# All stores of the rebuilt weights on one DMA queue

**Trace summary.** The page is one execution under the profiler, slowest core; times in us unless marked ns, Lnnn a source line. Parts: engine busy times, 40 slices in busy tenths (PEclk is TensorE's granted clock), DMA queues, the critical chain, the costliest instruction groups (busy, mean ns, idle before and its releaser), DMA issues.

```text
span 5222.5 us, 41718 instructions; the slowest of 8 cores (5197.2 to 5222.5 us)
## 1 busy us (share of the span) xinstructions
PE 2958.3 (57%) x12832; PEld 1172.2 (22%) x12832; DVE 1440.6 (28%) x1876; ACT 925.5 (18%) x1519; POOL 214.5 (4%) x312
## 2 busy tenths in 40 slices
PE   1222222222499996767682111111999995899996
PEld 0000000000244441111131000000444432344432
DVE  3333333334522223444306333333101002210002
ACT  2222222222100003333311212112000001100001
POOL 0000000000000000000000011100000000000000
PEclk9999999999999997777795555555999997899998
DMA  3444444444454331000054667776444344444344
GB/s 90 101 106 102 101 105 103 101 106 115 113 77 79 72 71 51 25 25 33 17 73 147 96 97 107 101 101 102 154 153 153 114 136 145 157 151 153 118 136 141
DMA packets 462375, 538.43 MB, mean 103 GB/s; under 512 B 156080, under 2 KB 371120, under 8 KB 451632
## 3 DMA queue, kind: packets, MB, share of 16 engines
q1 hardware_dynamic: 344272, 347.21, 22.3%
q0 software_dynamic: 87424, 104.63, 12.0%
q10 hardware_dynamic: 30464, 83.92, 8.4%
HBM read 405.40 MB, written 134.22 MB: 103 GB/s over the span
## 4 chain that ended last, share of the span: by engine, by line
PE 42%; DMA 19%; ACTq 15%; DVE 13%; issue 4%; ACT 3%; POOL 2%; DVEq 0%; SPq 0%; POOLq 0%
ACTq L160 15%; PE pq L689 10%; PE pgE L1081 9%; PE puE L1087 9%; PE pdE L1130 5%; DMA gct<-tau_gu 5%; DMA wdsb<-wbuf_d 5%; DMA dct<-tau_dn 4%; DVE gwo L442 3%; DMA di<-dct 3%; PE pav L226 2%; PE prow L222 2%; PE po L903 2%; PE psc L824 2%; DVE rs L859 2%
## 5 line engine op out<-in xcount | busy, mean ns | idle before, releaser
L421 PE MATMUL pguA<-Ug,atsb 16*128 16x512 bf16 x512 | 267.4, 598 | 990.8 <-DVE Ug L387 919.5
L1081 PE MATMUL pgE<-x2f,wgsb 128*128 128x512 bf16 x2048 | 778.9, 380 | 14.3 <-DMA wusb<-wbuf_u 14.3
L1087 PE MATMUL puE<-x2f,wusb 128*128 128x512 bf16 x2048 | 778.6, 380 | 0.0
L442 DVE CAST_PREDICATED gwo<-gm,pguA 128x512 bf16<-128x512 uint8 x512 | 353.8, 691 | 804.6 <-ACT gwo L437 763.2
L689 PE MATMUL pq<-x2T,wq 128*128 128x512 bf16 x2560 | 555.2, 380 | 12.4 <-DMA wq<-wqkvT 12.4
L550 PE MATMUL pdnA<-Ud,atsb 16*128 16x512 bf16 x256 | 133.7, 598 | 648.9 <-DVE Ud L519 614.1
L1130 PE MATMUL pdE<-actsb,wdsb 128*128 128x512 bf16 x2048 | 460.5, 381 | 59.3 <-DMA wdsb<-wbuf_d 58.5
L437 ACT CAST gwo<-pguB 128x512 bf16<-128x512 f32 x512 | 300.1, 586 | 938.0 <-issue 681.4
L421 PEld LDWEIGHTS pguA<-Ug,atsb 16*128 16x128 bf16 x512 | 56.6, 111 | 1194.5 <-issue 1194.5
L689 PEld LDWEIGHTS pq<-x2T,wq 128*128 128x128 bf16 x2560 | 250.7, 98 | 316.7 <-issue 16.8
L1102 DVE TENSOR_TENSOR actsb<-silsb,puE 128x512 bf16<-128x512 bf16 x128 | 88.1, 688 | 816.5 <-ACT silsb L1097 816.5
(11 more groups left out here) (80 smaller groups left out, 2155.4 us busy)
## 6 DMA issues: line engine op xcount, KB each, us to landing
wgsb<-wbuf_g SPq DMA_DIRECT2D x128, 512.0 KB, 3.6
wusb<-wbuf_u SPq DMA_DIRECT2D x128, 512.0 KB, 4.5
wdsb<-wbuf_d SPq DMA_DIRECT2D x128, 512.0 KB, 3.8
gi<-gct ACTq DMA_DIRECT2D x512, 64.0 KB
wbuf_g<-gwo SPq DMA_DIRECT2D x64, 512.0 KB, 6.0
wbuf_u<-gwo POOLq DMA_DIRECT2D x64, 512.0 KB, 3.1
wq<-wqkvT POOLq DMA_DIRECT2D x24, 1024.0 KB, 10.9
gm<-wgmask_gu ACTq DMA_DIRECT2D x64, 256.0 KB, 2.7
```

What stands on the lines that cost most here:

```text
L421: t.matmul(pp[:, :], at_sb[u_:u_ + 16, :], U[b][u_:u_ + 16, cc:cc + 512], start=True, stop=True, tile_position=(u_, 0)))
L442: v.copy_predicated(o_, m_, pp[:, :]))
L1081: t.matmul(pg[bi][:, :], wg[o % 4][:, h * 128:h * 128 + 128], x2f[:, h * 512:h * 512 + 512], start=(h == 0), stop=(h == 15)))
L1087: t.matmul(pu[bi][:, :], wu[o % 4][:, h * 128:h * 128 + 128], x2f[:, h * 512:h * 512 + 512], start=(h == 0), stop=(h == 15)))
```

**Timings so far.**

| | before |
|---|---|
| median time of 3 runs | 5229.72 us |
| time of the profiled execution | 5224.05 us |
| its span, slowest core | 5222.5 us |
| granted TensorE clock, mean | 0.865 |
| chain that ended last: DMA issues on ScalarE's queue (L160) | 15% |
| the same: landing of gct<-tau_gu / of dct<-tau_dn | 5% / 4% |
| down build, 2867 to 3600 us: DMA share / GB/s | 0.72 / 99 |
| down build: DVE busy / ACT busy | 240.05 us / 144.17 us of 733 |

**Reference program.**

```python
x = x + layernorm(attention(layernorm(x), w_qkv, b_qkv, w_out, b_out))   # 4 x 2048 x 2048, 16 heads, causal

# Catmull-Rom spline through about 130,156 control points, for 16.8 million weights
t = linspace(0, n_ctrl - 1, out_size * in_size)
i = clip(floor(t), 0, n_ctrl - 2); f = t - i
p0, p1, p2, p3 = cp[i - 1], cp[i], cp[i + 1], cp[i + 2]
w = 0.5 * (2*p1 + (p2 - p0)*f + (2*p0 - 5*p1 + 4*p2 - p3)*f**2 + (3*p1 - p0 - 3*p2 + p3)*f**3)

gate_w, up_w, down_w = three such splines    # 8192 x 2048, 8192 x 2048, 2048 x 8192
h = layernorm(x)
x = x + layernorm((silu(h @ gate_w.T) * (h @ up_w.T)) @ down_w.T)
```

**Change tried.** The stores of the rebuilt chunks were issued in turn by SP and by GpSimd. Now SP issues all of them. Their streams, buffers and the marks they wait for stay the same; the loads of taps and tau stay on GpSimd.

```diff
-                        stq = "Y" if cw % 2 == 0 else "G"
-                        sch.wait(stq, evmark[c * 8 + w * 4 + 3])
+                        sch.wait("Y", evmark[c * 8 + w * 4 + 3])
                         stok[cw] = sch.dma(
-                            stq, wb[:, c * GCH:(c + 1) * GCH],
+                            "Y", wb[:, c * GCH:(c + 1) * GCH],
                             WO[cw % 2][:, :],
                             f"ws{cw % 2}")
...
                     od = DCH // 64
-                    stq = "Y" if c % 2 == 0 else "G"
-                    sch.wait(stq, evmark[c * NCG + NCG - 1])
+                    sch.wait("Y", evmark[c * NCG + NCG - 1])
                     stok[c] = sch.dma(
-                        stq,
+                        "Y",
                         AP(wbuf_d, c * od,
                            [[64 * D, 128], [D, 64], [1, od]]),
                         AP(WO[buf], 0, [[DCH, 128], [od, 64], [1, od]]),
```

**Effect.** Run time went down by 3.1%.

The changed kernel took 5067.61 us (median of 8 runs, 5062.27 to 5073.74) where the kernel before took 5229.21 us (median of 8). The ratio is 0.9694, with a 95% interval of 0.9682 to 0.9705: 3.1% faster, 161.6 us by the medians. That is 37 us more than the 125 us forecast, and 2.4 us beyond the fast end of the range. Some executions, two of the eight of the kernel before among them, ran with one half of the chip at a lower clock and longer; ratios and intervals leave them out, and where a profile fell on one, stage times are the means of the four other cores.

The account below looks back on a forecast made before the run. The prediction took the two weight-building stages as chains through buffers, not limited by one engine. Its terms, 30 + 122 - 27 = 125 us, gave 5105 us, with a range of 5070 to 5175 us.

Parts of the forecast that it names:

- Two stages, added: Gate/up and down weight builds: each got its own gain, about 30 us and about 122 us before a 27 us charge.
- The gate/up term: Gate/up build: without the store, loads land early; at best 0.5 us a chunk over 63 chunks, about 30 us.
- the down term: Down build: the 8.1 us later expansion after every second chunk should go, 15 times, about 122 us.
- The charge of 27 us: Down build: 4 to 5 us more DMA work a pair makes copies land later; 1.8 us a pair charged.
- The other side: Down build: DMA engines can't be filled beyond three quarters, 53 us a pair instead of 47; 5290 us, milder form about 5165.

**Why the prediction was right in its mechanism and 37 us short.**

**The main cause.** The kernel gained 161.6 us (5229.2 to 5067.6) because GpSimd's loads of taps and tau no longer stand behind a store. With all stores left on their old queues and only the loads put ahead of GpSimd's store, the kernel was already 2.8% faster (ratio 0.9721), against 3.1% for the change. Both builds are chains through double buffers, and both had the landing of a tau load on the chain (5% and 4% of it); after the change it is not among the lines of the chain. The two stages paid for different things. When all stores were moved but the loads still held back until the last predicated copy, gate/up lost 42.8 of its 61.1 us: there it was the place in GpSimd's order of work. Down lost only 13.6 of its 97.8 us: there it was the place behind the store on one queue.

**Two stages, added: right.** The prediction gave each build its own term. With the gate/up stores moved alone, that stage fell from 1227 to 1166 us and the down stage stayed at 723; the ratio was 0.9879.

**The gate/up term, 30 us: this is the step that failed.** The prediction held that "the four casts ahead of the expansion end at 617.16 + 2.60 = 619.76", took that end as the earliest start of the expansion, and so allowed 0.5 of the 0.67 us up to its start at 620.43 in a chunk. Nothing in the program makes the expansion wait for the end of the last cast, and it did not: after the change the last cast of 0.59 us begins at 628.52 and the expansion at 628.65. The stage gained 61.1 us. When the expansion was made to wait for the cast, the stage took 1206.1 us: 20.9 us of gain, below the 30 forecast. The other 40.2 us come from issuing during the cast: 0.46 us a chunk of overlap, and 0.18 us from the end of the casts to the issue that the wait itself adds. The term also charged nothing for slower copies, which it did for down: over the stage the way to the expansion became 81.2 us shorter, and the expansion's copies 20.0 us longer. The trace of the kernel before had shown such an overlap, with the mask load that follows the other four casts:

```profile
630.55 2.60 ACT L437 CAST gwo<-pguB 128x512 bf16<-128x512 f32 x4 [10.79 <-issue]
...
632.65 0.33 ACTq L160 DMA_DIRECT2D gm<-wgmask_gu  x1
```

The casts run until 633.15, and a transfer is issued at 632.65, half a microsecond earlier. That row was the warning against a sum that begins at the cast's end. The term came out 31 us too small, and that is most of the 37 us missed; the down term adds 3 and what lies outside the builds 3.

**The down term, 122 less 27 us: right in its cause, and close in part by luck.** The stage gained 97.8 us, against 95. The gross part is what it was read to be: after every second chunk the expansion started 13.8 us after the multiply on average (14.2 us in the chunk that was read) and now starts 6.1 us after it. Over the stage that is 115.2 us, less 17.4 us for longer copies. Both parts were forecast too large, by 7 and by 10 us, and the errors nearly cancel. The wait for the last predicated copy was not the costly part. When the loads were held to that wait but the store stayed on the other queue, the waits for the expansion grew by only 2.2 us over the stage. What cost time was to be issued 3 us behind the store's start and to land in 13.2 us behind its 1 MB.

The Trainium skill, page "DMA: Bandwidth & Descriptors", section "Issuing engines are not separate DMA queues", says that starting transfers from several engines "will only save the time on the sequencer it takes to initiate the DMA". This case shows more: issued at once behind a 1 MB store, the tau load took 13.2 us to land on the store's own queue, and 9.5 us at most on another.

**The charge of 27 us: right in its place, wrong in its reason, and 17.4 us when measured.** It assumed 4 to 5 us more DMA work a pair of down chunks, because a store of the synchronizing engine was read as 11.8 us of all 16 DMA engines and GpSimd's estimated at 7. A pair had 34.2 us of work before and 35.0 us after on the slowest cores, 0.8 us more, and 32.3 and 33.2 us on the mean of the eight. The 11.8 us came from the core where that store was dearest: the mean of the eight is 9.4 us (8.1 to 11.8), after the change too (8.3 to 10.7). GpSimd's store can only be estimated: its queue took 0.251 x 46.7 = 11.7 us a pair with the loads, and 0.090 x 40.4 = 3.6 us without the store, so about 8.1 us if the loads cost the same in both. What came back is in the expansion's own copies: in the chunks read, from their start to the multiply it was 13.93 and 13.24 us in a pair before, and it is 14.18 and 14.13 us after. Nearly the same work had to be done in a shorter time; that this is the reason is not shown by a run of its own.

**The other side.** The fear that the DMA engines can't be filled beyond three quarters did not come true: their share in the down build rose from 0.72 to 0.84 on the slowest cores. Three quarters was what the dearest cores showed before; the mean of the eight was 0.69 in the steady part, and rose to 0.82.

**What to carry to other kernels.**

Where an engine's queue holds a small early load behind a large late store, move the store or put the load first: here they gave 3.1% and 2.8%. The Trainium skill, page "DMA: Bandwidth & Descriptors", section "SWDGE vs HWDGE vs iDMA", states that a transfer that casts must be issued by GpSimd; the f32 to bf16 loads of this kernel are on the software queue in every trace, and no run here tried them elsewhere. When a chain through ScalarE is costed, look in the trace where a transfer that follows a cast without a wait starts: here it was after the cast's start, not after its end. And read a DMA cost from more than one core: the same store took 8.1 to 11.8 us of the DMA engines, depending on the core.

**What the runs showed of the hardware.**

- ScalarE issued a transfer 0.13 us after the start of a 0.59 us cast ahead of it. Against a wait for the cast's end this was worth 40 us of 5068 in 63 chunks.
- For the down build, a 1 MB store in pieces of 64 elements was no better from GpSimd, although its queue moved it in few packets (4,679 with the loads in 500 us, where the other queue moved 84,795). With every second store there and the loads out of its way, the down stage took 643.8 us against 625.6, and the expansion's copies took 16.36 us after that store and 13.32 us after the other. The cause stays open: with all stores on the synchronizing engine and the loads held back, every second expansion also took 2926.99 - 2910.74 = 16.25 us, so it may be that store and loads together are in the copies' way, not the kind of queue. The rows of that run:

```profile
2926.99 2.28 DVE L519 TENSOR_TENSOR Ud<-di 64x4096 bf16<-64x4096 bf16 x1 [5.39 <-DMA di<-dct]
...
2933.05 6.50 ACTq L160 DMA_DIRECT2D di<-dct  x4
...
2946.60 2.28 DVE L519 TENSOR_TENSOR Ud<-di 64x4096 bf16<-64x4096 bf16 x1 [3.87 <-DMA di<-dct]
```

- The even and the odd cores changed places. Before, the odd cores needed 1233.9 us for the gate/up build and the even ones 1220.2; after, the odd ones needed 1159.2 us and the even ones 1172.6. The same was so in each run whose loads were ahead of or apart from the stores (1158.8 and 1170.6 us with the loads first); with all stores moved and the loads held back the two were within 1 us (1209.2 and 1208.2). No run isolates why.
